# A hybrid convolution, attention and expert block on one core: a small product left out ahead of the scores, tokens written twice and turned in pairs, and ranks made in two products

**Profiler page.** The page is one execution under the profiler, slowest core; times in us unless marked ns, Lnnn a source line. Parts: engine busy times, 40 slices in busy tenths (PEclk is TensorE's granted clock), DMA queues, the critical chain, the costliest instruction groups (busy, mean ns, idle before and its releaser), DMA issues.

```text
span 870.7 us, 22770 instructions
## 1 busy us (share of the span) xinstructions
PE 775.1 (89%) x8182; PEld 484.1 (56%) x8182; DVE 617.6 (71%) x1522; ACT 430.0 (49%) x828; POOL 393.9 (45%) x450
## 2 busy tenths in 40 slices
PE   4789999999987899699988788889999999999970
PEld 3757777777765566387776633233444443434450
DVE  6568989898874676438879757777666667676754
ACT  2536666666662344345534254554545454545540
POOL 1044555545541111004777773777744444444550
PEclk9969999999995999899989889899999999999995
DMA  6027301111008960000004112222232323222109
GB/s 217 1 44 115 56 12 24 26 27 27 3 2 267 338 201 3 2 2 15 28 28 73 31 40 37 52 50 52 52 54 39 52 40 50 44 48 36 26 7 289
DMA packets 182358, 54.64 MB, mean 63 GB/s; under 512 B 157472, under 2 KB 176897, under 8 KB 182000
## 3 DMA queue, kind: packets, MB, share of 16 engines
q1 hardware_dynamic: 168688, 43.44, 23.8%
q0 software_dynamic: 8704, 8.54, 3.0%
q10 hardware_dynamic: 4864, 1.31, 0.7%
HBM read 25.19 MB, written 28.51 MB: 62 GB/s over the span
## 4 chain that ended last, share of the span: by engine, by line
PE 42%; DVE 10%; issue 3%; ACT 2%; DMA 1%; ACTq 0%; POOL 0%; SPq 0%; DVEq 0%; POOLq 0%
PE bank L1344 19%; PE bank L1365 10%; PE bank L1282 2%; PE bank L1377 2%; PE bank L1352 2%; PE bank L1369 2%; PE bank L1273 1%; PE bank L1255 1%; PE bank L1264 1%; PE bank L1291 1%; DVE av_og L1514 1%; DVE norm_T L1765 1%; ACT norm_T L1472 1%; DVE residual L1785 1%; DVE norm_T L1783 1%
## 5 line engine op out<-in xcount | busy, mean ns | idle before, releaser
L1765 DVE TENSOR_TENSOR norm_T<-norm_T,bank 128x512 f32<-128x512 f32 (+7 forms) x234 | 136.6, 591 | 100.1 <-ACT norm_T L1472 96.0
L1236 POOL DMA_INDIRECT chosen_out<-ex_out,ex_id x144 | 142.6, 990 | 126.3 <-DVE norm_T L1765 63.9
L1344 PE MATMUL bank<-ex_xt,ex_w 64*128 64x512 f32 (+7 forms) x780 | 183.4, 590 | 17.5 <-DVE norm_T L1765 7.3
L1227 POOL DMA_INDIRECT slot_x<-rows,slots x128 | 124.3, 971 | 86.6 <-issue 70.6
L1472 ACT ACTIVATE norm_T<-bank 128x512 f32<-128x512 f32 (+7 forms) x234 | 122.4, 526 | 82.7 <-PE bank L1344 78.3
L1344 PEld LDWEIGHTS bank<-ex_xt,ex_w 64*128 64x128 f32 x780 | 71.1, 189 | 98.8 <-issue 63.3
L1365 PE MATMUL bank<-norm_T,ex_w 128*64 128x512 f32 (+7 forms) x390 | 102.1, 576 | 0.8 <-ACT ex_w L1459 0.8
L451 POOL TENSOR_TENSOR probs<-shifted,win_rden 128x512 f32<-128x512 f32 x64 | 66.7, 1043 | 14.5 <-DVE win_rden L623 8.5
L1365 PEld LDWEIGHTS bank<-norm_T,ex_w 128*64 128x64 f32 x390 | 29.7, 139 | 69.1 <-issue 64.2
L1465 ACT ACTIVATE norm_T<-bank 128x512 f32<-128x512 f32 (+7 forms) x39 | 21.8, 559 | 80.8 <-PE bank L1369 80.8
L443 POOL TENSOR_TENSOR xp<-norm_T,one_of_each 128x256 fp32r<-128x256 f32 x32 | 19.7, 615 | 83.9 <-PE ps_c L512 83.7
(11 more groups left out here) (266 smaller groups left out, 1471.0 us busy)
## 6 DMA issues: line engine op xcount, KB each, us to landing
slot_x<-blank SPq DMA_DIRECT2D x1, 17028.0 KB, 56.4
ex_x<-slot_x SPq DMA_DIRECT2D x128, 64.0 KB
norm_T<-chosen_out SPq DMA_DIRECT2D x8, 512.0 KB, 7.1
w_rows<-in_L_ffn_w_dram SPq DMA_DIRECT2D x32, 84.0 KB
wlocal_in<-in_L_conv_w_local_dram SPq DMA_DIRECT2D x6, 384.0 KB, 9.9
chosen_out<-ex_out,ex_id POOLq DMA_INDIRECT x144, 2.2
residual<-in_x_dram SPq DMA_DIRECT2D x2, 1024.0 KB, 7.0
residual<-in_x_dram SPq DMA_DIRECT2D x4, 512.0 KB, 7.4
```

What stands on the lines that cost most here:

```text
L1227: eng.indirect_dma_start(s.slot_x[:, :], bass.IndirectOffsetOnAxis(slot[:, k, tile:tile + 1], 0), rows[m % RING][:, k, t, :], None).then_i ...
L1236: eng.indirect_dma_start(s.chosen_out[:, :], bass.IndirectOffsetOnAxis(ex_id[k % OUTS][some, j:j + 1].bitcast(U32), 0), out[k % OUTS][some ...
L1344: eng.matmul(ps[b][:, 0:width(k)], w13[par][halves(i), c * HCHUNK:(c + 1) * HCHUNK], xt[par][halves(i), 0:width(k)], start=True, stop=True ...
L1765: eng.tensor_tensor(h[par][:, c, columns(c, k)], act[c % DEEP][:, columns(c, k)], ps_3[c % deep3(k)][:, columns(c, k)], ALU.mult).then_inc ...
```

**Starting point.**

- three runs: 868.36 us median (866.83 to 872.11)
- the profiled execution: 872.92 us
- its span: 870.7 us
- PE busy: 775.1 us (89%), mean granted clock 0.94
- DVE busy: 617.6 us (71%)
- ACT busy: 430.0 us (49%)
- POOL busy: 393.9 us (45%)

**Task.**

```python
x = x + conv_attention(_gn(x))     # windows of 8x8, 8 heads, and a 3x3 convolution of the values
t = tokens(x)                      # 32 x 256 tokens of 64 channels
t = t + axial(_ln_t(t))            # one 32x32 map per head over the images, gated by a sigmoid
t = t + experts(_ln_t(t))          # 8 experts of 682 hidden units, the 2 best for each token
# axial:
att = softmax(einsum('slhc,tlhc->sth', q, k) * scale, axis=1)
o = einsum('sth,tlhc->slhc', att, v) * g
# experts:
logits = flat @ router_w.T;  topk_probs, topk_idx = top_k(softmax(logits), 2)
y = einsum('neh,ech->nec', silu(h1) * h3, w2);  out = einsum('ne,nec->nc', gates, y)
```

**Patch.** Four edits. (1) The product L482 is gone. (2) In the axial block DVE writes each token twice in a row (`ax_z` has 2x64 columns for each tile and token), and PE turns one tile and both copies with one transpose of 128x128, in place of two products with the identity for each tile. On DVE the first copy of the odd group (L917, bank 1) comes behind `ax_z`, where it stood ahead of the Newton step. (3) In the routing, `turn(m)` turns two tiles with one transpose, in place of one product for each. (4) `ranks` makes the sums over earlier tiles and the counts in one product of 72 columns, and adds the places inside a tile in a second one; it had three.

```diff
--- before.py
+++ after.py
@@ -479,7 +479,6 @@
                     eng.wait_ge(ya_n, n + 1)
                     eng.wait_ge(yd_n, n + 1)
                     wait(eng, sub_n, 2 * n)
-                    eng.matmul(ps_s[0][0:D, 0:2], s.ident[:, 0:D], s.ident[:, 0:2], start=True, stop=True)
                     for t in range(2):
                         for half in range(2):
                             w = 2 * half + t
@@ -782,7 +781,7 @@
             return own.enter_context(nc.sbuf_tensor(name, shape, dt))
 
         b = NormBuffers(tmp, "ax")
-        z = [tmp(f"ax_z{i}", [P, PAIR, C]) for i in range(2)]
+        z = [tmp(f"ax_z{i}", [P, PAIR, 2, C]) for i in range(2)]
         y = [tmp(f"ax_y{i}", [P, 4, GTOK]) for i in range(2)]
         part = tmp("ax_att_parts", [P, 2, P])
         att = tmp("ax_att", [P, HEADS, BATCH])
@@ -837,9 +836,7 @@
                     eng.wait_ge(z_n, j // 2 + 1)
                     wait(eng, xt_n, j)
                     for t in range(GROUP):
-                        for i in range(2):
-                            last = eng.matmul(ps_x[halves(i), t * P:(t + 1) * P], z[j // 2 % 2][:, j % 2 * GROUP + t, :], s.ident[:, :],
-                                              start=True, stop=True)
+                        last = eng.transpose(ps_x[:, t * P:(t + 1) * P], z[j // 2 % 2][:, j % 2 * GROUP + t].rearrange("p i c -> p (i c)"), s.ident[:, :])
                     last.then_inc(x_n, 1)
 
                 def right_side(j):
@@ -934,15 +931,16 @@
                         mine.then(eng.tensor_reduce(b.var[:, :], b.sq[:, :, :], AX.X, ALU.add))
                         eps = 1e-5
                         eng.tensor_scalar(b.var[:, :], b.var[:, :], (1 + eps) / C, eps * eps, ALU.mult, ALU.add).then_inc(var_n, 1)
-                    if m >= 1:
-                        right_side(2 * m - 1, 1)
                     if m < PAIRS:
                         newton_norm(eng, mine, b, root_n, m + 1)
                         eng.wait_ge(center_n, m + 1)
                         wait(eng, x_n, 2 * (m - 1))
-                        eng.tensor_tensor(z[m % 2][:, :, :], b.xc[:, :, :], b.rstd[:, :].unsqueeze(2).to_broadcast(wide), ALU.mult).then_inc(z_n, 1)
+                        twofold = [P, PAIR, 2, C]
+                        eng.tensor_tensor(z[m % 2][:, :, :, :], b.xc[:, :, :].unsqueeze(2).to_broadcast(twofold),
+                                          b.rstd[:, :].unsqueeze(2).unsqueeze(3).to_broadcast(twofold), ALU.mult).then_inc(z_n, 1)
                         eng.wait_ge(z_n, m + 1)
                     if m >= 1:
+                        right_side(2 * m - 1, 1)
                         right_side(2 * m - 1, 3)
 
                 mine = Steps(eng, soft_n)
@@ -1286,10 +1284,9 @@
                 def turn(m):
                     eng.wait_ge(center_n, m + 1)
                     eng.wait_ge(gc_n, min(2 * (2 * m + 2) + 2, 2 * GROUPS))
-                    for t in range(PAIR):
-                        pair, i = divmod(t, 2)
-                        last = eng.matmul(home_of_x(m)[halves(i), pair * P:(pair + 1) * P], xc[m % 2][:, t, :], s.ident[:, :],
-                                          start=True, stop=True)
+                    for pair in range(GROUP):
+                        last = eng.transpose(home_of_x(m)[:, pair * P:(pair + 1) * P], xc[m % 2][:, 2 * pair:2 * pair + 2, :].rearrange("p t c -> p (t c)"),
+                                             s.ident[:, :])
                     last.then_inc(x_n, 1)
 
                 def ranks(m):
@@ -1297,10 +1294,10 @@
                     if m == 0:
                         eng.wait_ge(order_n, 2)
                     by_token = "p e t -> p t e"
-                    places = ps_q[:, RANKS].rearrange("p (t e) -> p t e", e=EXPERTS)
-                    eng.matmul(places, lower[:, :], chosen[:, :, 1:PAIR + 1].rearrange(by_token), start=True, stop=False)
-                    eng.matmul(places, ones[:, :], ahead[:, :, 0:PAIR].rearrange(by_token), start=False, stop=True)
-                    eng.matmul(ps_q[:, COUNTS], ones[:, :], ahead[:, :, PAIR], start=True, stop=True).then_inc(ranked_n, 1)
+                    places = ps_q[:, RANKS.start:COUNTS.stop].rearrange("p (t e) -> p t e", e=EXPERTS)
+                    eng.matmul(places, ones[:, :], ahead[:, :, :].rearrange(by_token), start=True, stop=True)
+                    eng.matmul(places[:, 0:PAIR, :], lower[:, :], chosen[:, :, 1:PAIR + 1].rearrange(by_token), start=False, stop=True,
+                               skip_group_check=True).then_inc(ranked_n, 1)
 
                 def logits(m):
                     eng.wait_ge(xt_n, m + 1)
```

**Effect.** Change in run time: -1.1%.

The changed kernel took 860.70 us (median of 5 runs, 859.51 to 861.95) beside 868.36 us for the kernel before (5 runs): the measured ratio is 0.9887, 95% interval [0.9853, 0.9921], where the two medians alone give 0.9912. The forecast was 854.7 with a range of 850 to 861, so the time lies at the upper end of the range. The median of the kernel before turned out low: in three further sets of runs the same kernel had medians of 870.79 (29 runs), 871.07 (17) and 871.03 us (17). The changed kernel beside the second of these took 859.23 us (5 runs), ratio 0.9857 [0.9835, 0.9878]. The gain is thus 7.7 us by the first pair of medians, 12.0 by the pair of profiled executions (872.92 and 860.91) and 11.8 by the later pair.

What follows compares the result with a forecast made beforehand. PE was taken to bound convolution and axial block, with ACT's chain holding the routing's logits. Gains of 4.8 (convolution), 5.9 (axial) and 3.0 (routing) sum to 13.7 us: 859.2 profiled, 854.7 on the median, range 850 to 861.

Steps and rivals of the forecast that it cites:

- stage 1: Convolution stage: removing L482 saves PE 0.15 us in each of 32 images, 4.8 us in all.
- even turn, a pass: Axial block, even group's turn as four transposes: PE gains 0.55 us a pass.
- the two prices, 0.60 and 0.44: Even axial turn's gain: near 0.60 us if one tiling-mode drain is saved, 0.44 by the row of four transposes.
- odd turn, a pass: Axial block, odd group's turn: gains 0.14 us, not 0.44, as PE then waits 0.30 for ACT's copy (L883).
- first turn, at half clock: First axial pass: four transposes at half clock replace L841's 1.97 us, gaining 0.8 us.
- wide `ax_z` ahead of the first turn: First axial pass: DVE's doubled `ax_z` lies bare ahead of the first turn and costs 0.5 us.
- last pass: Last axial pass: with no square on ACT, both turns give their gain in full, 1.0 us.
- routing: Routing: first turn 0.5, fifth and seventh together 0.9, last 0.9, ranks 0.7; four turns zero; sum 3.0 us.
- DVE taking back stage 1: Convolution: DVE's chain is the true limit, period stays 6.38 us, gain 8.9 us, time 859.5; chance 0.12.
- the copies behind `ax_z`: Axial block: copies end 1 us late, PE waits before scores, 4.2 us lost, time 858.9; chance 0.10.
- ACT did hold the routing's turns: Routing: L1433 on ACT holds logits, four turns give zero; rival that ACT doesn't hold turns: 851, chance 0.05.
- one of the signs that the prediction named against itself: Axial block: PEclk below 1.00 between 280 and 340 us would make the axial term wrong; clock-fall rival's chance 0.03.

Runs made afterwards that it cites:

- early write: 17 MB write of blank rows moved into the end of the convolution stage: on the changed kernel 854.64 us, on the kernel before 869.28 us.
- edit 2 alone: Kernel before with only the axial change (wide `ax_z`, four transposes, DVE's first odd copy behind `ax_z`): 868.22 us, ratio 0.9969.
- edits 3 and 4: Each alone on the kernel before: routing's turn as transposes, 869.63 us (ratio 0.9992); ranks in two products, 869.89 us (ratio 0.9978).
- the order changed: Changed kernel with `turn_conv` between odd axial turn and scores, and ACT's routing square behind its copy: 855.27 us, ratio 0.9824.
- edit 1 alone: Kernel before without the small product L482 and nothing else: 864.93 us beside 870.79, ratio 0.9932.

**Why the prediction was right, and where it was not.**

**The bounds were read rightly.** PE set the convolution: 6.38 to 6.23 us an image, to the hundredth, and all 4.8 us came. DVE's load of 92% (166.47 of 180 us) did not matter: PE is busy for all of the 180 us.

**The sum of 13.7 us.** With the large transfer out of the way the change is worth 14.6 us by medians. Where it lies, the gain is 11.8. The two profiles with the early write (spans 867.2 and 852.7) show where the gain lies:

| stretch | forecast | measured |
|---|---|---|
| up to the first axial turn | 4.3 (4.8 less 0.5) | 5.5 |
| first to last axial turn | 5.9 (4.2, 0.8, 0.4 and half of the last pass) | 5.3 |
| last axial to last routing turn | 2.6 (the other half, and the routing without its last turn) | 2.4 |
| behind it | 0.9 | 1.2 |

The total is near 13.7 in part by luck: the 1.2 us too many in the first stretch are of the size by which edit 2 alone, with nothing changed there, also came early (1.6). The terms one by one:

| term | forecast | measured |
|---|---|---|
| stage 1 | 4.8 | 4.8 by the period; first axial turn 6.0 earlier in the profile |
| even turn, a pass | 0.55 | 0.59: 0.49 (1.03 to 0.54), and 0.10 off L832 ahead of it (1.93 to 1.83); of the two prices, 0.60 and 0.44, the higher one |
| odd turn, a pass | 0.14 | 0.05 |
| pass | 0.7 | 0.63 |
| first turn, at half clock | 0.8 | 0.87 (6.56 to 5.69 between the first two turns) |
| odd turn of the first pass | 0.4 | 0.38 (1.43 to 1.05) |
| wide `ax_z` ahead of the first turn | -0.5 | -0.54 |
| last pass | 1.0 | 0.6 (15.89 to 15.26 from the odd turn before it to the end of the scores): the even scores wait 0.76 for the copies, the odd ones 0.33, so the turns don't give both in full |
| routing | 3.0, of it 0.9 the last turn | 2.1 by the medians of edits 3 and 4. Up to the start of the last turn 2.9 in the first two profiles and 2.4 in those with the early write, but edit 2 alone shows 2.9 as well, so the profiles can't price it |

**The step that failed in the mechanism** is the odd turn, which was to give 0.14 us and gave 0.05. I wrote that PE would wait 0.30 us ahead of L848 for ACT's copy to `norm_T`. The wait came, of the same size, but one product earlier, ahead of the scores, and for the copy of the last bank. That operand stood in the code as plainly as the other: scores(2m-2) read what `right_side` of the even group had just given. I looked for the reader of the turn's result and not for the wait next behind the turn. ACT's times themselves were right (its copy ends 1.89 us behind the turn, 1.93 in the forecast). That the pass came out near is luck: the 0.98 us from the turn's start to the scores happen to be close to the old turn of 1.03.

**What was left out** is the stalls beside the 17 MB write. They stood in the trace of before, without a releaser, in the first part of the axial block, and I took the period from a pass behind them (320.72 us). In the profile after they cost 4.5 us, from start to start, with a half-clock stretch behind them from 309.8 to 313.2, in the one before 2.75; by medians moving the write is worth 4.6 us after and 1.75 before, which is the 2.8 us between 14.6 and 11.8. Why they cost more after the change was not shown.

**Two smaller slips.** PE was said to ask for `ax_z` at 330.0, 0.7 ahead of 330.70; on the scale of ACT's and DVE's times, which hang on the odd turn, only the odd turn's 0.14 may be taken off. It did no harm: the slack of the copies came out at 0.34, against 0.2 to 0.3. And the chances given add to 0.81 for a gain above 1% and 0.16 for one within it, not 0.78 and 0.19.

**The step from the profile to the median.** The first median was 868.36 and the profiled execution 872.92; I subtracted the 4.5 between them. Further runs put the kernel before at 871.0. From there the sum gives 857.3, with the stalls 859 to 860, which is what was measured. About 2.6 of the 6.0 us of the miss is this, and 2.8 what the stalls cost more after than before.

**The rivals.** DVE taking back stage 1 (859.5) and the copies behind `ax_z` (858.9) give times near the measured one. The first did not happen, the image period is 6.23. The second did not happen in the steady passes, where the even scores have no bracket, but it did in the last pass, with 0.76 us. A time near a rival's is no evidence for it. ACT did hold the routing's turns; the order changed, 0.25 us a period came free.

**The clock** stayed up in the axial block where there were no stalls (1.00 from 313 to 339 us), although the scores now have a wait of 0.32 us a pass. Beside the transfer it fell for a while in two profiles: in the changed kernel's first, where L848 took 3.59 instead of 1.99 us behind the stall of 1.65 (mean clock 0.97 from 290 to 340 us), and in that of edit 2 alone (0.93), behind the stall of 2.59. This is one of the signs that the prediction named against itself, PEclk below 1.00 between 280 and 340 us. The four profiles with the old turns and the same transfer have 1.00 from 290 to 340 us, and so have all five with the write moved. The Trainium skill (TensorE: Matmul & The Clock Gate, Part 4: PE-mode transpose) says that transposes don't count as busy PE for the clock in the same way. With 1.27 us of transposes in each pass (0.61 and 0.66) and no stalls, no row here shows an effect of it; beside the stalls, half clock in two of the five profiles with transposes and in none of the four without would fit it, and is too little to show it.

**What to carry to other kernels.**

When an instruction on the bounding engine gets shorter, list every wait of the next two instructions behind it, not only the readers of its result; the way of the last operand, product to copy to product (0.98 us here), is a floor under it. Look at the first and the last pass of a loop by themselves: what is hidden in a steady pass can lie bare there. Look at stalls without a releaser separately, by the transfers that run at the time, and take the period from a stretch with them and from one without; a large write that nobody needs soon should run beside the stage that it doesn't disturb, and what is issued behind it on its queue moves with it. Gains won in a stretch with stalls don't add to the removal of the stalls.

**What was not expected of the hardware.**

A write of 17 MB, 338 GB/s at a DMA share of 1.09, cost PE 3 to 6 us in the axial passes of the profiles before and after and nothing in the convolution. A short load issued behind it landed behind it: the routing stood 14.65 us for the router's weights. The half-clock stretches differ from profile to profile (mean clock 0.53 and 0.72 between 43 and 61 us), and a single pair of profiles is uncertain by that: the routing took 145.0 us before and 145.6 with edit 1 alone, but 142.1 with edit 2 alone, and none of these three differ there.
